# Last stage of an attention and expert layer: the fourth picks added by VectorE and GpSimd instead of TensorE, a norm chain of three-operand forms, norm groups of 4, 4, 4, 3, 1

## The chip, the cores and the metric

One core of a Trainium2 chip runs the whole program. The metric is device microseconds, the median of several executions. Engines are named as in the profile: PE is TensorE's matmul, PEld its weight load, DVE is VectorE, ACT is ScalarE, POOL is GpSimd, SP is SyncE, which here issues DMAs. A row of the profile names the line of the kernel (L1086), the operation, the written and read tiles, the shape and the count.

## What is computed

The input is 16 batches of 512 tokens with 128 features. Two residual layers follow each other, and each adds the layer norm of what it computes. The first is a causal weighted mean with two projections. The second is a mixture of 16 experts, of which every token takes the best 4. Only the end of the second matters here:

```python
x = x + _layernorm(_L0_ffn_ref(_layernorm(x), ...))
# inside _L0_ffn_ref:
topv, topi = jax.lax.top_k(logits, TOP_K)              # 4 of 16
w = jax.nn.softmax(topv, axis=-1)
sel = jnp.take_along_axis(exp_out, topi[..., None], axis=2)
fused = jnp.sum(w[..., None] * sel, axis=2)            # sum of 4 picks
# _layernorm: (x - mean) / sqrt(var + 1e-5)
```

## The kernel before

The work has three stages. The first runs over the 16 batches: attention part, routing, and the rows scattered to DRAM by expert. The second runs over tiles of 256 rows, each of one expert. Its results, already weighted, go to a DRAM tensor `expert_out` that holds four rows ("picks") for each token. The third stage, the one that the change touches, runs over the 16 batches again. The tile `R` already holds each token's weighted expert biases, and `X` the residual input. The order on each engine is written out by hand, with semaphores between the engines.

- SP (L516 to L528) loads the four picks of each token of a batch, 1 MB, into one of eleven buffers `picks` (these lie over tiles of earlier stages, so that the profile names them rows_all, outs, spare, W1S and W2S). Batches 11 to 15 reuse the buffers of batches 0 to 4, and wait on `summed`, which says that PE has read them. Behind the sixteen loads the same queue issues the sixteen stores of `X`, each after `added`.
- PE (L1079 to L1087) sums the four picks of a batch in PSUM: for each pick a matmul of the identity with 128x512 f32, which the trace records as two passes. The sums of four batches fit (`psS`), so batch b waits for `z_ready` of batch b-4.
- DVE (L1501 to L1517) adds `R` to the sum of a batch (L1507) and takes its statistics (L1510, four bn_stats). After each norm group it runs the chain of `norm_steps` (L102 to L131): small operations on one number for each token, most of which need the one before. They give a scale and a shift, by an integer first guess and three Newton steps for 1/sqrt. The groups are `NORM_GROUPS`, here 4, 4, 4, 2, 1, 1 batches. `norm_steps` is called once more, at the start of the kernel (L1106).
- ACT (L831 to L839) applies scale and shift to the four tiles of each batch.
- POOL (L588 to L594) adds the result to `X` (`add_x`), after it has issued the last transfers of stage two.

Of the kernel before, what the change touches and what calls it, by code (L numbers as in the profile page):

```python
# [5 lines left out]
ALU = mybir.AluOpType  # L6
# [9 lines left out]
D = 128  # L16
NB, T = 16, 512
# [42 lines left out]


PICKS = BT * K * D
NORM_GROUPS = ((0, 4), (4, 4), (8, 4), (12, 2), (14, 1), (15, 1))


class Signal:
# [36 lines left out]
def norm_steps(v, c, stats, rstd, nmr, scr, last, shift=None):  # L103

    me, m2e, mo, m2o = stats[:, :, 1], stats[:, :, 2], stats[:, :, 4], stats[:, :, 5]
    total, diff, q, var, y, a = (scr[:, k] for k in range(6))
    v.wait_ge(c.sem, c.now())
    v.tensor_tensor(total, me, mo, ALU.add).then_inc(c.sem, c.step())
    v.tensor_tensor(diff, me, mo, ALU.subtract).then_inc(c.sem, c.step())
    v.tensor_tensor(q, m2e, m2o, ALU.add).then_inc(c.sem, c.step())  # L110
    v.wait_ge(c.sem, c.now())
    v.tensor_scalar(q, q, 1.0 / D, EPS, ALU.mult, ALU.add).then_inc(c.sem, c.step())
    v.tensor_tensor(diff, diff, diff, ALU.mult).then_inc(c.sem, c.step())
    v.wait_ge(c.sem, c.now())
    v.scalar_tensor_tensor(var, diff, 0.25, q, ALU.mult, ALU.add).then_inc(c.sem, c.step())
    v.wait_ge(c.sem, c.now())
    v.tensor_scalar(y.bitcast(I32), var.bitcast(I32), -0.5, float(0x5F3759DF), ALU.mult, ALU.add).then_inc(c.sem, c.step())
    for n in range(3):
        v.wait_ge(c.sem, c.now())
        v.tensor_tensor(a, y, y, ALU.mult).then_inc(c.sem, c.step())  # L120
        v.wait_ge(c.sem, c.now())
        v.scalar_tensor_tensor(a, a, -0.5, var, ALU.mult, ALU.mult).then_inc(c.sem, c.step())
        v.wait_ge(c.sem, c.now())
        v.scalar_tensor_tensor(rstd if n == 2 else y, a, 1.5, y, ALU.add, ALU.mult).then_inc(c.sem, c.step())
    v.wait_ge(c.sem, c.now())
    if shift is None:
        v.scalar_tensor_tensor(nmr, total, -0.5, rstd, ALU.mult, ALU.mult).then_inc(last, 1)
    else:
        v.scalar_tensor_tensor(nmr, total, -0.5, rstd, ALU.mult, ALU.mult).then_inc(c.sem, c.step())
        v.wait_ge(c.sem, c.now())  # L130
        v.tensor_tensor(nmr, nmr, shift, ALU.add).then_inc(last, 1)  # L131


NORM_STEPS = 17


def build(nc, x, W1, b1, w2, b2, Wc, bc, keys, fw1, fb1, fw2, fb2, rw, rb, out):
# [7 lines left out]
    with ExitStack() as ctx:  # L145
# [20 lines left out]
        with ExitStack() as work:  # L166
# [244 lines left out]
            groups_set = sem("groups_set")  # L411
            picks_in = [sem(f"picks_in{i}") for i in range(len(picks))]
            summed = sem("summed")
            z_ready = sem("z_ready")
            z_steps = sem("z_steps")
            ln4_ready = sem("ln4_ready")
# [39 lines left out]
            with nc.Block() as block:  # L456
                @block.sync
                def _(sp):
                    def load_x(q):
                        at = slice(X_CUTS[q], X_CUTS[q + 1])  # L460
                        sp.dma_start(X[:, at, :], x_tiles[:, at, :]).then_inc(x_in[q], 16)

                    load_x(0)
                    load_x(1)
                    for m in range(GROUPS):
                        e = slice(2 * m, 2 * m + 2)
                        sp.dma_start(raw1[:, e].rearrange("p e (c d) -> p e c d", c=FC), w1_src[:, e]).then_inc(raw_in[m], 16)
                        sp.dma_start(raw2[:, e], w2_src[:, e, :]).then_inc(raw_in[m], 16)
                        if m == 3:
                            load_x(2)  # L470
                    load_x(3)
                    load_x(4)

                    def load(n, h, q):
                        sp.wait_ge(turned.sem, turned.free(n, GROUP))
                        sp.wait_ge(match_ready.sem, match_ready.free(n, GROUP))
                        at = sp.value_load(tile_tab[0:1, 1, bass.ds(n, 1)], min_val=0, max_val=E * REGION)
                        sp.dma_start(rows2[q][:], dispatch[bass.ds(at, SLOTS), :].rearrange("(h p) w -> p h w", p=P))\
                          .then_inc(rows_in[q], 16)

                    def pad(at):
                        sp.dma_start(dispatch[bass.ds(at, SLOTS), :].rearrange("(h p) w -> p h w", p=P), blank[:])\
                          .then_inc(padded, 16)

                    sp.wait_ge(tab_ready, 1)
                    for b in range(FULL_AT[0] + 1):
                        landed(sp, b)
                    at_turn = full_tiles(FULL_AT[0]) // TURN
                    for k in range(TURN):
                        load(*tile(0, k))  # L490
                    sp.wait_ge(pads_at, 1)
                    pad(E * REGION)
                    for e in range(E):
                        load(*tile(1 + e // TURN, e % TURN))
                        pad(sp.value_load(pad_at[0:1, e:e + 1], min_val=e * REGION, max_val=e * REGION + TOKENS))
                    with sp.Fori(1 + E // TURN, at_turn) as t:
                        for k in range(TURN):
                            load(*tile(t, k))
                    for b in FULL_AT[1:]:
                        landed(sp, b)  # L500
                        if b == FULL_AT[-1]:
                            break
                        for k in range(TURN):
                            load(*tile(at_turn, k))
                        at_turn += 1
                        assert at_turn * TURN <= full_tiles(b)
                    sp.wait_ge(padded, 16 * (E + 1))
                    with sp.Fori(at_turn, TILES // TURN) as t:
                        for k in range(TURN):
                            load(*tile(t, k))  # L510


                    sp.wait_ge(groups_set, 1)
                    used = sp.value_load(all_groups[0:1, 0:1], min_val=TOKENS * K // SLOTS // GROUP, max_val=TILES // GROUP)
                    for q in range(GROUP):
                        sp.wait_ge(returned[q], used * 32)  # L516
                    for b in range(NB):
                        if b == EARLY:
                            sp.wait_ge(up_psum.sem, up_psum.done(TILES - 1, 1))
                        elif b == EARLY + 4:  # L520
                            sp.wait_ge(down_psum.sem, down_psum.done(TILES - 1))
                        elif b >= len(picks):
                            sp.wait_ge(summed, b - len(picks) + 1)
                        sp.dma_start(picks[picks_of(b)], expert_tiles[:, b * BT:(b + 1) * BT]).then_inc(picks_in[picks_of(b)], 16)
                    for b in range(NB):
                        sp.wait_ge(added, b + 1)
                        sp.dma_start(out_tiles[:, b * BT:(b + 1) * BT, :], X[:, b * BT:(b + 1) * BT, :]).then_inc(stored, 16)
                    sp.wait_ge(stored, 16 * NB)  # L528

                @block.gpsimd  # L530
                def _(pool):
# [53 lines left out]
                    with pool.Fori(n // TURN, TILES // TURN) as t:  # L585
                        for k in range(TURN):
                            send(*tile(t, k))

                    def add_x(b):
                        pool.wait_ge(zn_ready, b + 1)  # L590
                        at = slice(b * BT, (b + 1) * BT)
                        pool.tensor_tensor(X[:, at, :], X[:, at, :], R[:, at, :], ALU.add).then_inc(added, 1)

                    for b in range(NB):  # L594
                        add_x(b)
                    for q in range(GROUP):
                        pool.wait_ge(returned[q], 32 * (TILES // GROUP))
# [245 lines left out]
                def _(pe):  # L843
# [237 lines left out]
                    for b in range(NB):  # L1081
                        picked_up(pe, b)
                        if b >= 4:
                            pe.wait_ge(z_ready, b - 3)
                        for k in range(K):
                            ins = pe.matmul(psS[b % 4], ident[:], picks[picks_of(b)][:, :, k, :], start=(k == 0), stop=(k == K - 1))  # L1086
                        ins.then_inc(summed, 1)  # L1087

                @block.vector
                def _(v):  # L1090
# [408 lines left out]
                        split_and_choose(*tile(LAST, k))  # L1499

                    v.wait_ge(b2_ready, NB)  # L1501
                    c = Chain(z_steps, 0, 0)
                    for g, (b0, count) in enumerate(NORM_GROUPS):
                        for b in range(b0, b0 + count):
                            at = slice(b * BT, (b + 1) * BT)
                            v.wait_ge(summed, b + 1)
                            v.tensor_tensor(R[:, at, :], psS[b % 4], R[:, at, :], ALU.add).then_inc(z_ready, 1)  # L1507
                            v.wait_ge(z_ready, b + 1)
# [37 lines left out]
```

## Time and profile before

| | us |
|---|---|
| median of 3 runs | 883.23 (882.79 to 886.16) |
| the profiled execution | 888.41 |
| its span, first to last instruction | 886.5 |

| engine | busy us | share of the span |
|---|---|---|
| PE | 755.3 | 85% |
| DVE | 721.6 | 81% |
| ACT | 601.6 | 68% |
| POOL | 580.3 | 65% |

The busy shares are means over three stages with different limits. The last stage takes the span from about 805 us on. A start time in a row is counted from the start of the span. Brackets at the end of a timeline row give the engine's idle time before the instruction and what ended it. Where a timeline merges instructions (x4), the duration is that of the whole group; instructions may overlap a little.

### The profile page before, as it was taken

The numbers are of one execution on the slowest core, as the hardware profiler recorded it, in microseconds if no ns is written. First come the engines' busy times: TensorE is split into PE (matmuls) and PEld (weight loads), VectorE is DVE, ScalarE is ACT, GpSimd is POOL, SyncE is SP. The second block draws the span as 40 slices with busy tenths as digits, with TensorE's granted clock in tenths as the row PEclk, the third lists the DMA queues.
The fourth block names the chain that finished last, engine by engine and source line by source line (L and its number), as shares of the span: only waits on it lengthen the run. The fifth ranks groups of instructions, "written<-read, shape, count | busy, mean of one in ns | idle before, by whom it ended". The sixth has DMA issues, their size and how long they took to land.

```text
span 886.5 us, 27125 instructions
## 1 busy us (share of the span) xinstructions
PE 755.3 (85%) x7025; PEld 581.2 (66%) x7026; DVE 721.6 (81%) x2549; ACT 601.6 (68%) x1507; POOL 580.3 (65%) x581
## 2 busy tenths in 40 slices
PE   4888888888888644999999999999999999989980
PEld 1565555555555432888888888888888889875430
DVE  5358888888888864999998898999899999974774
ACT  4645555555655431988988889888888899871451
POOL 2004777777777777777777777777777766663342
PEclk9998998899889755999999999999999999999995
DMA  9900111111111113444332333333332322248931
GB/s 270 309 3 34 58 61 58 57 58 61 58 58 61 58 57 97 141 145 128 98 97 93 97 97 97 98 95 95 98 95 94 99 90 74 76 163 315 349 95 47
DMA packets 92378, 93.83 MB, mean 106 GB/s; under 512 B 13073, under 2 KB 72058, under 8 KB 92328
## 3 DMA queue, kind: packets, MB, share of 16 engines
q1 hardware_dynamic: 74080, 57.31, 21.6%
q0 software_dynamic: 17568, 35.77, 11.0%
q8 instruction: 16, 0.26, 0.1%
q10 hardware_dynamic: 680, 0.22, 0.1%
q14 instruction: 34, 0.28, 0.1%
HBM read 50.87 MB, written 44.45 MB: 108 GB/s over the span
## 4 chain that ended last, share of the span: by engine, by line
PE 58%; DVE 17%; issue 9%; ACT 8%; DMA 3%; POOL 3%; ACTq 1%; DVEq 0%; SPq 0%; POOLq 0%
PE psU L1033 7%; PE bank L914 7%; PE psU L1035 6%; PE psU L1034 6%; PE bank L1049 6%; PE bank L1051 5%; PE bank L1053 5%; PE bank L1086 3%; PE bank L1017 3%; PE psU L1086 2%; PE bank L939 2%; DVE outs L1221 2%; POOL expert_out L566 2%; ACT outs L696 2%; DMA expert_out<-xproj,back 2%
## 5 line engine op out<-in xcount | busy, mean ns | idle before, releaser
L566 POOL DMA_INDIRECT expert_out<-xproj,back x288 | 300.3, 1043 | 103.3 <-issue 80.9
L558 POOL DMA_INDIRECT dispatch<-rows_all,place x256 | 254.1, 992 | 99.8 <-issue 77.8
L1049 PE MATMUL bank<-W2S,hT 128*128 x1152 | 159.0, 220 | 4.9 <-issue 2.1
L1033 PE MATMUL psU<-xT,W1S 128*128 128x256 f16 x576 | 158.6, 275 | 3.8 <-issue 1.6
L1051 PE MATMUL bank<-W2S,hT 128*128 x1152 | 159.1, 220 | 0.0
L1053 PE MATMUL bank<-W2S,wctx 128*128 x1152 | 158.6, 219 | 0.0
L1034 PE MATMUL psU<-xT,W1S 128*128 128x256 f16 x576 | 158.0, 274 | 0.0
L1035 PE MATMUL psU<-xT,W1S 128*128 128x256 f16 x576 | 157.9, 274 | 0.0
L790 ACT ACTIVATE xn<-psU,b1T,unscale 128x256 f32<-128x256 f32 x288 | 139.3, 564 | 25.6 <-DVE wctx L1464 10.6
L790 ACT ACTIVATE xT<-psU,b1T,unscale 128x256 f32<-128x256 f32 x288 | 139.4, 563 | 17.4 <-issue 8.0
L1464 DVE SCALAR_TENSOR_TENSOR wctx<-xn,scales,hT 128x512 f16<-128x512 f32 x144 | 108.2, 752 | 5.1
L1464 DVE SCALAR_TENSOR_TENSOR wctx<-xT,scales,hT 128x512 f16<-128x512 f32 x144 | 108.2, 751 | 5.1
L1049 PEld LDWEIGHTS bank<-W2S,hT 128*128 128x128 f16 x1152 | 88.8, 98 | 17.6 <-issue 11.1
L806 ACT ACTIVATE xproj<-bank,meta 128x128 f32<-128x128 f32 x288 | 91.3, 379 | 5.8 <-PE bank L1053 5.8
L1053 PEld LDWEIGHTS bank<-W2S,wctx 128*128 128x128 f16 x1152 | 88.3, 98 | 0.0
L1051 PEld LDWEIGHTS bank<-W2S,hT 128*128 128x128 f16 x1152 | 85.2, 98 | 0.7
L1462 DVE TENSOR_SCALAR hT<-xn,scales 128x512 f16<-128x512 f32 x144 | 75.9, 527 | 7.0 <-ACT xn L790 3.5
L1462 DVE TENSOR_SCALAR hT<-xT,scales 128x512 f16<-128x512 f32 x144 | 70.5, 489 | 2.8 <-PE bank L1053 2.7
L1033 PEld LDWEIGHTS psU<-xT,W1S 128*128 x576 | 56.1, 97 | 25.0 <-issue 11.0
L798 ACT ACTIVATE xT<-bank 128x256 f32<-128x256 f32 x144 | 57.7, 401 | 21.2 <-PE bank L1017 20.1
L1017 PE MATMUL bank<-ident,rows 128*128 128x128 f16 x576 | 56.5, 221 | 18.2 <-issue 11.1
L1035 PEld LDWEIGHTS psU<-xT,W1S 128*128 x576 | 56.6, 98 | 7.5
(272 smaller groups left out, 1344.6 us busy)
## 6 DMA issues: line engine op xcount, KB each, us to landing
rows<-dispatch SPq DMA_DIRECT2D x144, 144.0 KB
W1S<-expert_out SPq DMA_DIRECT2D x6, 1024.0 KB, 13.2
expert_out<-xproj,back POOLq DMA_INDIRECT x288
W1S<-in_L_ffn_w_dram SPq DMA_DIRECT2D x8, 512.0 KB, 7.1
W2S<-in_L_ffn_w_dram SPq DMA_DIRECT2D x8, 512.0 KB, 8.7
dispatch<-rows_all,place POOLq DMA_INDIRECT x256, 2.3
W2S<-expert_out SPq DMA_DIRECT2D x4, 1024.0 KB, 14.6
out_dram<-X SPq DMA_DIRECT2D x16, 256.0 KB, 2.3
```

The costliest lines, as they stand in the source:

```text
L558: pool.indirect_dma_start(dispatch[:, :], bass.IndirectOffsetOnAxis(ap=place[u][:, j * K + k:j * K + k + 1], axis=0), rows[u][:, j, :], No ...
L566: pool.indirect_dma_start(expert_out[:, :], bass.IndirectOffsetOnAxis(ap=back[q][:, s:s + 1], axis=0), y[q][:, s, :], None, bounds_check=l ...
L790: ins = act.activation(act_h[u][:, cc, :], psU[u][:, cc, :], ACT.Gelu, bias=b1T[:, bass.ds(e * FC + cc, 1)], scale=unscale[:, 0:1])
L806: ins = act.activation(y[q][:, s, :], psY[s][:, 0:D], ACT.Copy, scale=meta[q][:, 2 * s + 1:2 * s + 2])
L1033: pe.matmul(psU[u][:, cc, :], wh, hi, start=True, stop=False)
L1034: pe.matmul(psU[u][:, cc, :], wh, lo, start=False, stop=False)
L1035: ins = pe.matmul(psU[u][:, cc, :], wl, hi, start=False, stop=True)
L1049: pe.matmul(psY[s][:, 0:D], h_hi[u][:, cc, rows_of[s]], wh, start=(cc == 0), stop=False)
L1051: pe.matmul(psY[s][:, 0:D], h_hi[u][:, cc, rows_of[s]], wl, start=False, stop=False)
L1053: ins = pe.matmul(psY[s][:, 0:D], h_lo[u][:, cc, rows_of[s]], wh, start=False, stop=(cc == FC - 1))
L1462: v.tensor_scalar(h_hi[u][:, s, :], act_h[u][:, s, :], scales[:, 2:3], None, ALU.mult).then_inc(c.sem, c.step())
L1464: v.scalar_tensor_tensor(h_lo[u][:, s, :], act_h[u][:, s, :], scales[:, 2:3], h_hi[u][:, s, :], ALU.mult, ALU.subtract).then_inc(h_ready.s ...
```

## The change

Four edits, all in the last stage except that `norm_steps` is shared with the one early call.

1. For batches 0, 1 and 4 to 15 PE sums three picks instead of four. The fourth pick is added to `R`: for batches 0 and 1 by a tensor_tensor of DVE ahead of its loop, for batches 4 to 15 by a tensor_tensor of POOL. Batches 2 and 3 stay as they were. DVE's L1507 waits for that addition.
2. POOL's order is written out: fourth picks of batches 4 to 7, then the adds to `X` of batches 0 to 7 in turn with the fourth picks of 8 to 15, then the adds to `X` of batches 8 to 15. SP's reloads of buffers wait, besides `summed`, for the addition of the fourth pick.
3. `norm_steps` uses scalar_tensor_tensor in place of every tensor_tensor. The epsilon goes into an earlier operation, and the three Newton steps (nine operations) become a longer first step (four) and one Newton step (three). 18 operations become 15. One tensor_scalar stays, the integer first guess.
4. `NORM_GROUPS` becomes 4, 4, 4, 3, 1.

```diff
-NORM_GROUPS = ((0, 4), (4, 4), (8, 4), (12, 2), (14, 1), (15, 1))
+NORM_GROUPS = ((0, 4), (4, 4), (8, 4), (12, 3), (15, 1))
+FOURTH_V = (0, 1)
+FOURTH_POOL = tuple(range(4, NB))
@@ norm_steps
-    v.tensor_tensor(total, me, mo, ALU.add).then_inc(c.sem, c.step())
-    v.tensor_tensor(diff, me, mo, ALU.subtract).then_inc(c.sem, c.step())
-    v.tensor_tensor(q, m2e, m2o, ALU.add).then_inc(c.sem, c.step())
+    v.scalar_tensor_tensor(total, me, 1.0, mo, ALU.mult, ALU.add).then_inc(c.sem, c.step())
+    v.scalar_tensor_tensor(diff, me, 1.0, mo, ALU.mult, ALU.subtract).then_inc(c.sem, c.step())
+    v.scalar_tensor_tensor(q, m2e, D * EPS, m2o, ALU.add, ALU.add).then_inc(c.sem, c.step())
     v.wait_ge(c.sem, c.now())
-    v.tensor_scalar(q, q, 1.0 / D, EPS, ALU.mult, ALU.add).then_inc(c.sem, c.step())
-    v.tensor_tensor(diff, diff, diff, ALU.mult).then_inc(c.sem, c.step())
+    v.scalar_tensor_tensor(diff, diff, 0.25, diff, ALU.mult, ALU.mult).then_inc(c.sem, c.step())
     v.wait_ge(c.sem, c.now())
-    v.scalar_tensor_tensor(var, diff, 0.25, q, ALU.mult, ALU.add).then_inc(c.sem, c.step())
+    v.scalar_tensor_tensor(var, q, 1.0 / D, diff, ALU.mult, ALU.add).then_inc(c.sem, c.step())
...
-    for n in range(3):
-        v.wait_ge(c.sem, c.now())
-        v.tensor_tensor(a, y, y, ALU.mult).then_inc(c.sem, c.step())
-        v.wait_ge(c.sem, c.now())
-        v.scalar_tensor_tensor(a, a, -0.5, var, ALU.mult, ALU.mult).then_inc(c.sem, c.step())
-        v.wait_ge(c.sem, c.now())
-        v.scalar_tensor_tensor(rstd if n == 2 else y, a, 1.5, y, ALU.add, ALU.mult).then_inc(c.sem, c.step())
+    v.scalar_tensor_tensor(a, y, 1.0, y, ALU.mult, ALU.mult).then_inc(c.sem, c.step())
+    v.wait_ge(c.sem, c.now())
+    v.scalar_tensor_tensor(a, a, 1.0, var, ALU.mult, ALU.mult).then_inc(c.sem, c.step())
+    v.wait_ge(c.sem, c.now())
+    v.scalar_tensor_tensor(a, a, -10.0 / 3.0, a, ALU.add, ALU.mult).then_inc(c.sem, c.step())
+    v.wait_ge(c.sem, c.now())
+    v.scalar_tensor_tensor(y, a, 5.0, y, ALU.add, ALU.mult).then_inc(c.sem, c.step())
...
@@ SP, before each reload of a buffer
                             sp.wait_ge(summed, b - len(picks) + 1)
+                            if b - len(picks) in FOURTH_V:
+                                sp.wait_ge(fourth_v, FOURTH_V.index(b - len(picks)) + 1)
+                            if b - len(picks) in FOURTH_POOL:
+                                sp.wait_ge(fourth_pool, FOURTH_POOL.index(b - len(picks)) + 1)
@@ POOL
+                    def add_fourth(b):
+                        picked_up(pool, b)
+                        at = slice(b * BT, (b + 1) * BT)
+                        pool.tensor_tensor(R[:, at, :], R[:, at, :], picks[picks_of(b)][:, :, K - 1, :], ALU.add).then_inc(fourth_pool, 1)
+
...
-                    for b in range(NB):
+                    pool.wait_ge(b2_ready, NB)
+                    for b in range(4, 8):
+                        add_fourth(b)
+                    for b in range(4):
+                        add_x(b)
+                        add_fourth(b + 8)
+                    for b in range(4, 8):
+                        add_fourth(b + 8)
+                        add_x(b)
+                    for b in range(8, NB):
                         add_x(b)
@@ PE
-                        for k in range(K):
-                            ins = pe.matmul(psS[b % 4], ident[:], picks[picks_of(b)][:, :, k, :], start=(k == 0), stop=(k == K - 1))
+                        parts = K - 1 if b in FOURTH_V or b in FOURTH_POOL else K
+                        for k in range(parts):
+                            ins = pe.matmul(psS[b % 4], ident[:], picks[picks_of(b)][:, :, k, :], start=(k == 0), stop=(k == parts - 1))
@@ DVE
                     v.wait_ge(b2_ready, NB)
+                    for n, b in enumerate(FOURTH_V):
+                        at = slice(b * BT, (b + 1) * BT)
+                        picked_up(v, b)
+                        v.tensor_tensor(R[:, at, :], R[:, at, :], picks[picks_of(b)][:, :, K - 1, :], ALU.add).then_inc(fourth_v, 1)
```

## Rows read from the trace of the kernel before

**Rows 1.** Chain that ended last, in time: start us, us, engine, tile, line.

```profile
805.92 6.92 PE bank L1086 x16
812.84 6.87 PE psU L1086 x16
...
847.17 6.88 PE bank L1086 x16
854.08 0.70 DVE R L1507
...
871.78 4.37 issue
876.19 1.26 POOL X L592
```

**Rows 2.** Windows: length, busy us (count) of PE PEld DVE ACT POOL, PEclk, DMA, GB/s.

```profile
820.00:830.00 10.00, 10.00 (x25) 4.51 (x24) 7.25 (x33) 5.21 (x14) 2.94 (x3) 1.00 1.05 387
...
840.00:850.00 10.00, 10.00 (x24) 4.39 (x23) 5.67 (x22) 4.79 (x13) 5.08 (x4) 1.00 0.41 118
```

**Rows 3.** Timeline of DVE, first group: start us, us, instruction, [idle before].

```profile
809.51 0.69 DVE L1507 TENSOR_TENSOR R<-bank,R 128x512 f32<-128x512 f32 x1 [5.47 <-PE bank L1086]
...
819.74 0.69 DVE L1507 TENSOR_TENSOR R<-psU,R 128x512 f32<-128x512 f32 x1 [1.84 <-PE psU L1086]
820.47 0.87 DVE L1510 BATCH_NORM_STATS2 zstats<-R 128x6 f32<-128x128 f32 x4
821.38 0.19 DVE L108 TENSOR_TENSOR zscr<-zstats 128x16 f32<-128x16 f32 x1
...
824.38 0.17 DVE L129 SCALAR_TENSOR_TENSOR ln<-zscr,ln 128x16 f32<-128x16 f32 x1
824.59 0.17 DVE L131 TENSOR_TENSOR ln<-ln,nmr 128x16 f32<-128x16 f32 x1
824.68 0.68 DVE L1507 TENSOR_TENSOR R<-bank,R 128x512 f32<-128x512 f32 x1
```

**Rows 4.** Timeline of the start, unfiltered: the early call of the chain.

```profile
9.43 1.65 ACT L633 ACTIVATE xn<-X,ln_pre 128x128 f32<-128x128 f32 x4 [1.67 <-DVE ln_pre L127]
...
11.57 0.45 PE L846 MATMUL bank<-ident,spare 128*128 128x128 f32 x1 [11.57 <-DMA bc<-in_L_attn_bc_dram]
```

**Rows 5.** SP's queue, last pick load; then the DMA issues around 825 us, to landing.

```profile
825.37 2.58 SPq L524 DMA_DIRECT2D W1S<-expert_out  x1
...
W1S<-expert_out SPq DMA_DIRECT2D x2, 1024.0 KB, 14.3
```

**Rows 6.** Timelines of ACT and POOL, first group.

```profile
824.79 6.26 ACT L838 ACTIVATE R<-R,ln 128x128 f32<-128x128 f32 x16 [18.22 <-DVE ln L131]
...
826.53 1.27 POOL L592 TENSOR_TENSOR X<-X,R 128x512 f32<-128x512 f32 x1 [16.26 <-ACT R L838]
828.06 1.27 POOL L592 TENSOR_TENSOR X<-X,R 128x512 f32<-128x512 f32 x1 [0.26 <-ACT R L838]
```

**Rows 7.** Timeline of POOL at the start: two instructions back to back.

```profile
2.27 0.29 POOL L541 TENSOR_SCALAR_AFFINE_SELECT upto<-upto 128x128 f32<-128x128 f32 x1
2.51 0.52 POOL L543 MEMSET spare<- 64x512 f32 x1
```

**Rows 8.** Timelines of POOL and DVE: instructions of DVE that meet an addition of POOL.

```profile
854.06 1.27 POOL L592 TENSOR_TENSOR X<-X,R 128x512 f32<-128x512 f32 x1 [7.92 <-ACT R L838]
...
854.08 0.69 DVE L1507 TENSOR_TENSOR R<-bank,R 128x512 f32<-128x512 f32 x1 [0.27 <-PE bank L1086]
...
858.46 0.17 DVE L115 SCALAR_TENSOR_TENSOR zscr<-zscr 128x8 f32<-128x8 f32 x1
...
858.68 1.28 POOL L592 TENSOR_TENSOR X<-X,R 128x512 f32<-128x512 f32 x1 [0.28 <-ACT R L838]
858.87 1.11 DVE L120 TENSOR_TENSOR zscr<-zscr 128x8 f32<-128x8 f32 x1
...
865.28 1.26 POOL L592 TENSOR_TENSOR X<-X,R 128x512 f32<-128x512 f32 x1 [0.24 <-ACT R L838]
...
865.36 1.21 DVE L117 TENSOR_SCALAR zscr<-zscr 128x4 int32<-128x4 int32 x1
```

**Rows 9.** Groups by line and form: name, shapes, count, busy us, mean ns.

```profile
L1464 DVE SCALAR_TENSOR_TENSOR wctx<-xn,scales,hT 128x512 f16<-128x512 f32 x144 | 108.2, 752 | 5.1
...
L1302 DVE SCALAR_TENSOR_TENSOR W1S<-bank,scales,W1S 128x512 f16<-128x512 f32 x16 | 11.9, 745 | 0.0
```

More of the change, by code:

```diff
@@ new lines, in norm_steps @@
+    v.scalar_tensor_tensor(a, y, 1.0, y, ALU.mult, ALU.mult).then_inc(c.sem, c.step())
[3 more added lines that the diff above has]
+    v.scalar_tensor_tensor(a, a, -10.0 / 3.0, a, ALU.add, ALU.mult).then_inc(c.sem, c.step())
+    v.wait_ge(c.sem, c.now())
+    v.scalar_tensor_tensor(y, a, 5.0, y, ALU.add, ALU.mult).then_inc(c.sem, c.step())
+    v.wait_ge(c.sem, c.now())
+    v.scalar_tensor_tensor(a, y, 1.0, y, ALU.mult, ALU.mult).then_inc(c.sem, c.step())
@@ L125, in norm_steps @@
+    v.wait_ge(c.sem, c.now())
+    v.scalar_tensor_tensor(a, a, -27.0 / 1024.0, var, ALU.mult, ALU.mult).then_inc(c.sem, c.step())
+    v.wait_ge(c.sem, c.now())
+    v.scalar_tensor_tensor(rstd, a, 9.0 / 16.0, y, ALU.add, ALU.mult).then_inc(c.sem, c.step())
     v.wait_ge(c.sem, c.now())
@@ L130, in norm_steps @@
         v.wait_ge(c.sem, c.now())
-        v.tensor_tensor(nmr, nmr, shift, ALU.add).then_inc(last, 1)
-NORM_STEPS = 17
+        v.scalar_tensor_tensor(nmr, nmr, 1.0, shift, ALU.mult, ALU.add).then_inc(last, 1)
 def build(nc, x, W1, b1, w2, b2, Wc, bc, keys, fw1, fb1, fw2, fb2, rw, rb, out):
@@ L413, in build @@
             summed = sem("summed")
+            fourth_v = sem("fourth_v")
+            fourth_pool = sem("fourth_pool")
             z_ready = sem("z_ready")
@@ L1505, in _ @@
                             at = slice(b * BT, (b + 1) * BT)
+                            if b in FOURTH_V:
+                                v.wait_ge(fourth_v, FOURTH_V.index(b) + 1)
+                            if b in FOURTH_POOL:
+                                v.wait_ge(fourth_pool, FOURTH_POOL.index(b) + 1)
                             v.wait_ge(summed, b + 1)
```

## The prediction

> **What bounds the kernel now.** I read the chain that ended last first, then windows of the last stage, then its timeline engine by engine. In the chain [rows 1] the last stage is PE alone from 805.92 to 854.08 us: seven pieces of 16 passes, 6.87 us each. A batch has four picks and eight passes, so 3.43 us, and a pick costs 0.86 us. From 854.08 on the chain is DVE, then ACT and POOL; the last addition of POOL ends at 877.45, and 9.05 us follow it to the end of the span (the last store and the closing), which no edit touches. The windows [rows 2] confirm PE: busy 10.00 of 10 us at granted clock 1.00, while DVE has 5.67 to 7.25. They also show the DMA engines full (share 1.05, 387 GB/s) in one window and at 0.41 in the other, so the loads end while PE still has batches to sum. DVE follows PE: an addition to `R` and its statistics take 1.64 us (819.74 to 821.38), a chain of 18 operations 3.30 us (821.38 to 824.68) [rows 3].
>
> **PE.** Fourteen batches lose one pick, 14 x 0.86 = 12.0 us. DVE's first addition to `R` begins at 809.51 now [rows 3], and will at 808.65. Batch 1 follows 2.58 us later (six passes), batches 2 and 3 after 3.43 each, so batch 3 is ready at 818.1. The twelve others come at 2.58: batch 7 at 828.4, 11 at 838.7, 14 at 846.4, 15 at 849.0.
>
> **The chain.** A dependent step costs 0.21 us (824.38 to 824.59) [rows 3], and one that needs nothing new about 0.1. The new chain has 13 dependent positions for 15, and one independent operation less: 3.30 - 0.42 - 0.08 = 2.80 us. I take it for the small groups too, where it is a little long. The early call saves as much, and it is worth nothing: ACT's work after it ends at 9.43 + 1.65 = 11.08, and PE waits for a DMA until 11.57 [rows 4]. That DMA is the cover; without it 0.5 us would be gained.
>
> **DVE's two fourth picks.** They stand ahead of the loop, where DVE idles 5.47 us [rows 3]; PE starts on batch 0 at 805.92 [rows 1], so its picks are there by then. Two operations of the size of L1507 cost 1.4 us, 2.5 at the price of a held one. Both fit in the 4.6 us that are left, so nothing. Cover gone, they would cost 1.4.
>
> **Groups.** The end before has a chain for two, one and one batches. The new end is batches 12 to 14, a chain, batch 15, a chain: one chain fewer, and the last one starts after PE's last batch either way.
>
> **SP's new waits.** Behind them stand the later loads and all stores. The reload for batch 15 waits for POOL's fourth pick of batch 4. POOL is idle from 810.3 (16.26 us before 826.53 [rows 6]), so it can add that pick well before PE has summed the batch (820.7). The last load is issued at 825.37 and lands some 14.3 us later, at 839.7 [rows 5]. PE wants it at 846.4; POOL, for which it is the fifteenth addition of the row of 24 below, at 824.4 + 14 x 1.22 = 841.5 at the earliest. So the loads keep 6.7 us of reserve for PE and 1.8 for POOL: cost nothing, and if PE's reserve were gone, the end would move one for one.
>
> **The path through PE and DVE.** Batch 14 ready 846.4, + 1.64 + 2.80 (chain) + 1.64 (batch 15) + 2.80 = 855.3. From a chain's end to POOL's addition of its first batch take 1.85 us (824.68 to 826.53) [rows 3, 6], and 1.27 for the addition: 858.5, or 19.0 us earlier than 877.45. DVE's own work is as long: batch 11 ready 838.7 + 1.64 + 2.80 + 3 x 1.64 = 848.1, the time at which batch 14 is done too. So PE and DVE tie, and any delay of DVE's chains counts from group 2 on.
>
> **What POOL does to DVE.** A tensor_tensor of DVE between SBUF tiles that starts inside an addition of POOL ends with it [rows 8] (858.87 + 1.11 = 859.98 against 858.68 + 1.28 = 859.96). So does the integer tensor_scalar L117 (1.21 instead of 0.17). The addition L1507, with one input in PSUM, isn't held (0.69 at 854.08). L117 stays a tensor_scalar. With POOL busy most of the time it waits between nothing and 1.1 us in each of the chains of groups 2, 3 and 4: 0 to 3.3 us, half of it likely, 1.5. That gives 860.0.
>
> **Whether scalar_tensor_tensor waits too** is shown by no row: none of them starts inside an addition of POOL (the nearest, 858.46, ends just before one). Lower bound: never held, cost 0. Upper bound: held like the tensor_tensor. The nearest rows: the form takes as long with both inputs in SBUF (752 ns) as with one in PSUM (745) [rows 9], which is no sign of a second resource, though no proof. And holding goes by form, since a tensor_scalar with a single input is held [rows 8]. I take not held, at odds that they leave wide. The Trainium skill's page "SBUF — State Buffer", section "Who interferes with whom", speaks against it: a VectorE instruction with two SBUF inputs contends with a GpSimd instruction that reads SBUF. By that page the second case below is the result; the trace agrees for tensor_tensor (1.11 us at 858.87) and has no row for the other form.
>
> **POOL's own path.** It has 12 more additions. Its first `add_x` comes at 818.1 + 1.64 + 2.80 + 1.85 = 824.4, and 24 additions stand from there on (16 to `X`, the fourth picks of 8 to 15; those of 4 to 7 are done before, while POOL is idle). Each is 1.27 long. How far apart they run isn't shown: 1.53 us now [rows 6], but now each waits for ACT, whose batches come at that pace; unheld instructions overlap by 0.05 [rows 7]. So between 1.22 and 1.54 us, end between 853.7 and 861.0. I take 1.4, in between, as the new ones start with their waits met: 857.8, below DVE's path. The dearer end would set the end at 861.0.
>
> **Sum.** Latest of the paths: 860.0 by DVE with its waits, up to 861.0 by POOL; I take 860.25, so 17.2 us are gained. For the profiled execution: 888.41 (1.9 us more than the span) to 871.2. For the median, 5.2 us below it, 883.2 - 17.2 = 866.0. Own range: 19.2 gained (no wait, chains 0.1 shorter each) to 14.5 (861.0 by POOL, and 1.9 for additions held a little by DVE): 864.0 to 868.7.
>
> **Rivals.**
> - *Scalar_tensor_tensor is held.* Three steps pass for one addition of POOL (858.46 to 858.87) [rows 8]. 13 positions then take 13/3 x 1.54 = 6.7 us instead of 2.8. Four chains lose 15.6 us if each meets additions all the way; group 1 has 0.9 of reserve, and POOL runs dry in the later ones, as its next additions wait for these very chains. I take 10 us: 7 gained, 876.2, between 873 and 880. For: the pair of held forms [rows 8]. Against: the equal durations [rows 9].
> - *POOL's additions become the bound, slower.* Mechanism: reading the picks at a stride, or being held by DVE's own instructions, stretches an addition. From 824.4 to 877.45 there are 53.1 us for 24: at 2.21 us each the gain is gone. At twice 1.27 they take 61.0, end 885.4, 891.1 in all. For: nothing longer than 1.30 us occurs. Against: sixteen additions at 1.26 to 1.30 beside statistics and additions of DVE.
> - *Only partly stretched,* 1.8 to 2.0 us each, by the same mechanism: 867.6 to 872.4 for the end, 873 to 878 in all.
> - *The loads come late* by over 6 us, as SP's new waits hold the queue: each further us costs one; to undo everything, 23.
>
> **Chances.** Forecast 0.70; held scalar_tensor_tensor 0.20; partly stretched or late loads 0.06; slower 0.04. The range from 863.9 to 877.5 takes in nearly all of the first, most of the second. A measurement of this kernel tells about 0.5%, 4.4 us, from no change, so faster means under 878.8: 0.70 + 0.17 + 0.03 = 0.90; same 0.06; slower 0.04.
>
> **What would show it.** PE: three picks in six passes, the last pass at about 848.9. DVE: chains at 2.8 us, all steps 0.17 except L117 beside POOL. If scalar_tensor_tensors of 0.5 to 1.3 us stand inside POOL's additions, the first rival holds. POOL: additions of 1.27 us, and their distance. SP: last load landed before 841. Wrong would be: fourth picks of over 2 us, PE idle between batches, or an idle DVE in the third group.

## The result, and the profile after

| | kernel before | changed kernel |
|---|---|---|
| median, 20 runs each on the same chips | 886.16 us | 882.25 us |
| ratio after / before | | 0.9955, 95% interval 0.9937 to 0.9972 |
| profiled execution, span | 888.41, 886.5 | 880.86, 879.1 |

The change gained 4 us, not 17. (The 883.23 us ahead of the prediction were three runs; with twenty, the kernel before stands at 886.16, so the ratio is what counts.) The last stage began at different times in the two profiled executions, 805.75 and 802.02 us. I therefore measure it by itself, from PE's first pass on the picks to the end of POOL's last addition: 71.7 us before (805.75 to 877.45), 68.0 after (802.02 to 870.01). The difference, 3.7 us, is the measured gain. The 9.1 us behind the last addition are unchanged. The rows are PE's first before, then PE's first and POOL's last after:

```profile
805.75 3.65 PE L1086 MATMUL bank<-rows_all,ident 128*128 128x512 f32 x8
...
802.02 2.79 PE L1116 MATMUL bank<-rows_all,ident 128*128 128x512 f32 x6
...
868.75 1.26 POOL L612 TENSOR_TENSOR X<-X,R 128x512 f32<-128x512 f32 x1 [2.96 <-ACT R L867]
```

The windows, in the columns of [rows 2]:

```profile
820.00:830.00 10.00, 10.00 (x25) 4.40 (x24) 9.52 (x32) 6.26 (x16) 6.53 (x6) 1.00 1.05 387
830.00:840.00 10.00, 6.47 (x16) 2.70 (x15) 9.52 (x22) 2.32 (x7) 6.32 (x6) 0.98 0.72 241
840.00:850.00 10.00, 10.00 (x21) 4.24 (x20) 9.45 (x28) 3.94 (x11) 8.03 (x7) 0.85 0.36 106
```

DVE is now at 9.5 of 10 us in each window, where [rows 2] have 7.25 and 5.67, and PE falls to 6.47 in the middle one. The chain that ended last, start and duration, says the same. PE carries it to 814.27 only; from there on it is DVE, with pieces of 1.2 us on the small operations of the norm chain:

```profile
807.39 6.88 PE psU L1116 x16
814.29 0.70 DVE R L1545
815.02 0.88 DVE zstats L1548 x4
815.92 0.19 DVE zscr L113
816.34 1.22 DVE zscr L117
817.59 1.21 DVE zscr L119
818.82 1.20 DVE zscr L121
820.04 1.20 DVE zscr L124
```

Compare [rows 1], where PE carried it to 854.08. The timeline of DVE and POOL, unfiltered but for PE's rows left out, shows what holds DVE. This is the second group's chain:

```profile
828.93 0.72 DVE L113 SCALAR_TENSOR_TENSOR zscr<-zstats 128x16 f32<-128x16 f32 x1
...
829.57 1.26 POOL L612 TENSOR_TENSOR X<-X,R 128x512 f32<-128x512 f32 x1
829.58 1.30 DVE L114 SCALAR_TENSOR_TENSOR zscr<-zstats 128x16 f32<-128x16 f32 x1
830.79 1.27 POOL L607 TENSOR_TENSOR R<-R,W2S 128x512 f32<-128x512 f32 x1
830.80 1.30 DVE L115 SCALAR_TENSOR_TENSOR zscr<-zstats 128x16 f32<-128x16 f32 x1
832.01 1.26 POOL L612 TENSOR_TENSOR X<-X,R 128x512 f32<-128x512 f32 x1
...
832.13 1.18 DVE L117 SCALAR_TENSOR_TENSOR zscr<-zscr 128x16 f32<-128x16 f32 x1
833.24 1.27 POOL L607 TENSOR_TENSOR R<-R,rows_all 128x512 f32<-128x512 f32 x1
833.35 1.19 DVE L119 SCALAR_TENSOR_TENSOR zscr<-zscr 128x16 f32<-128x16 f32 x1
834.46 1.26 POOL L607 TENSOR_TENSOR R<-R,outs 128x512 f32<-128x512 f32 x1
834.57 1.18 DVE L121 TENSOR_SCALAR zscr<-zscr 128x16 int32<-128x16 int32 x1
835.79 0.17 DVE L124 SCALAR_TENSOR_TENSOR zscr<-zscr 128x16 f32<-128x16 f32 x1
```

A scalar_tensor_tensor that starts inside an addition of POOL ends with it: L117 at 832.13 + 1.18 = 833.31, POOL's addition at 832.01 + 1.26 = 833.27. In the five chains 19 steps are held so. One that starts inside an addition is not: it begins at 861.45, 0.01 us behind the start of an addition, and takes 0.16. POOL's next addition begins 1.22 us after the last one, 0.03 to 0.05 before that one ends, so one step of DVE passes for one addition. When POOL runs out of work (it waits for ACT, and ACT for this chain) the steps fall back to 0.17. The five chains take 6.9, 8.6, 6.5, 4.6 and 5.7 us, each from its first step to DVE's next instruction, the last one to its own end. The chains of [rows 3] took 3.3.

PE's idle time follows from it. Batch 12 must wait until DVE has emptied batch 8's sum. And POOL's first addition comes late, which [rows 6] could not show. From the timelines of PE and of POOL:

```profile
838.39 4.23 PE L1116 MATMUL bank<-outs,ident 128*128 128x512 f32 x6 [3.53 <-DVE R L1545]
...
805.94 0.98 POOL L581 DMA_INDIRECT expert_out<-xproj,back  x1 [0.30 <-issue]
816.26 3.70 POOL L607 TENSOR_TENSOR R<-R,W1S 128x512 f32<-128x512 f32 x3 [9.35 <-issue]
```

After that idle time PE needs 4.23 us for six passes instead of 2.74, since its granted clock is at the lower of its two levels for a while. In windows of 2 us, the one with the least:

```profile
840.00:842.00 2.00, 2.00 (x4) 0.86 (x3) 1.97 (x9) 2.00 (x7) 2.00 (x3) 0.50 0.21 59
```

It costs nothing, as DVE takes batch 12's sum at 850.27 only.

### The profile page after: what moved, and what is told of

The parts are those of the page before. It is cut to its first block, busy times and chain, and to the rows that moved or that the text cites. A ratio compares the mean times of both kernels' runs of the same rounds, so it can differ in the third digit from the quotient of the medians.

```text
span 879.1 us, 27064 instructions
## 1 busy us (share of the span) xinstructions
PE 739.8 (84%) x6997; PEld 573.1 (65%) x6998; DVE 730.2 (83%) x2515; ACT 602.3 (69%) x1507; POOL 594.7 (68%) x593
## 4 chain that ended last, share of the span: by engine, by line
PE 50%; DVE 22%; issue 11%; ACT 9%; POOL 3%; DMA 3%; ACTq 1%; DVEq 0%; SPq 0%; POOLq 0%
PE bank L943 6%; PE psU L1062 6%; PE psU L1064 5%; PE psU L1063 5%; PE bank L1078 5%; PE bank L1080 5%; PE bank L1082 5%; PE bank L1046 3%; POOL expert_out L581 3%; PE bank L968 2%; DMA expert_out<-xproj,back 2%; DVE outs L1251 2%; ACT outs L725 2%; DVE hT L1492 2%; ACT xT L819 2%
```

## The experiments

Theory H: every DVE instruction with both inputs in SBUF stands still while POOL adds, whatever its form, and as POOL's additions run back to back, a chain advances one step per addition. What TensorE saves by the fourth picks DVE loses in its chains. (R1 to R10 are the rivals that the expectations name.) The rivals here are that the form matters, that the loss has another source (PE's sums, the loads, POOL's late start), and that the gain came from the fourth picks. Ratios are against the kernel before, on the same chip; "stage" is the measure above, in the profiled execution. It is one execution, and the ratio rests on four to twenty, so that the two can differ by some us.

| kernel | ratio, interval | median, that of before | stage | chains |
|---|---|---|---|---|
| before | 1 | 886.16 | 71.7 | 3.3 3.3 3.3 6.1 5.1 4.1 |
| changed | 0.9955, 0.9937 to 0.9972 | 882.25, 886.16 | 68.0 | 6.9 8.6 6.5 4.6 5.7 |
| e1, PE sums four | 0.9925, 0.9899 to 0.9951 | 881.48, 887.53 | 66.7 | 2.8 2.8 2.8 2.8 5.7 |
| e2, tensor_tensor again | 0.9932, 0.9908 to 0.9956 | 881.46, 887.53 | 68.2 | 7.1 8.6 6.5 4.6 5.7 |
| e3, POOL's fourth picks left out | 0.9802, 0.9775 to 0.9829 | 870.49, 887.53 | 58.1 | 2.8 3.7 3.7 4.6 5.7 |
| e4, one input in PSUM | 0.9788, 0.9764 to 0.9812 | 869.64, 887.53 | 54.0 | 3.4 3.4 3.4 3.3 3.2 |
| e5, e4 with four picks on PE | 0.9898, 0.9868 to 0.9928 | 877.82, 887.36 | 64.7 | 3.4 3.4 3.4 3.3 3.2 |
| e6, memsets for fourth picks | 0.9852, 0.9819 to 0.9885 | 874.47, 887.36 | 60.3 | 2.8 5.2 4.9 4.6 5.7 |
| e7, a quarter of the loads from batch 3 on | 0.9950, 0.9931 to 0.9969 | 883.08, 887.36 | 67.3 | 6.4 8.6 6.5 4.6 5.5 |
| e8, e4 and batches 2, 3 on DVE | 0.9777, 0.9754 to 0.9800 | 867.62, 887.36 | 52.3 | 3.4 3.4 3.4 3.3 3.2 |
| e9, groups alone | 0.9960, 0.9937 to 0.9982 | 882.12, 886.25 | 68.1 | 3.3 3.3 3.3 3.8 6.1 |
| e10, fourth picks alone | 1.0030, 1.0007 to 1.0054 | 889.25, 886.25 | 74.7 | 7.4 9.2 7.0 6.1 5.0 4.1 |

### What each part is worth

**e10**, the first edit alone, with the old chain and the old groups:

```diff
-NORM_GROUPS = ((0, 4), (4, 4), (8, 4), (12, 3), (15, 1))
+NORM_GROUPS = ((0, 4), (4, 4), (8, 4), (12, 2), (14, 1), (15, 1))
+# norm_steps as in the kernel before
```

> The kernel before with the first edit alone: fourth picks on VectorE and GpSimd, old chain, old groups. Theory H: the chains of the first three groups, 3.3 us before, are held by the fourth picks' additions to 7 to 9 us each, 13 us in all, against the 12 us that TensorE saves: 2 to 4 us slower than the kernel before. Rival R10 (the edit brings its 12 us minus little): 6 us or more faster than the kernel before.

It is slower than the kernel before, by 3.0 us in the medians (the interval goes from 0.6 to 4.8) and 3.0 in the stage; R10 is out. PE gave 12 us back, and the chains of three groups took them: 7.4, 9.2 and 7.0 us for 3.3 each, with 4, 6 and 4 held steps.

**e9**, the groups alone:

```diff
-NORM_GROUPS = ((0, 4), (4, 4), (8, 4), (12, 2), (14, 1), (15, 1))
+NORM_GROUPS = ((0, 4), (4, 4), (8, 4), (12, 3), (15, 1))
```

> The kernel before with the new groups alone (4, 4, 4, 3, 1). Theory H, by the rows of the traces so far: the last four batches had three chains of 6.1, 5.1 and 4.1 us, and have two now, each met by additions to X; the end comes 3 to 4 us earlier than before. Rival R9 (the groups bring nothing, the gain of e1 comes from the shorter chain): within 1 us of the kernel before.

The ratio, 0.9960, is 3.5 us (1.6 to 5.6 by the interval), and the stage is 3.6 us shorter: nearly as much as the whole change gains. R9 is out.

**e1**, groups and chain without the fourth picks:

```diff
-FOURTH_V = (0, 1)
-FOURTH_POOL = tuple(range(4, NB))
+FOURTH_V = ()
+FOURTH_POOL = ()
```

> The changed kernel without its first edit: TensorE sums all four picks of every batch, and neither VectorE nor GpSimd adds a fourth pick. New chain, new groups. Theory H (any VectorE instruction with both inputs in SBUF stands still while GpSimd adds, and GpSimd's additions run back to back, so that one step of the chain passes per addition): only the additions to X are left on GpSimd, which meet the chains of the last two groups alone. Chains of 2.8, 2.8, 2.8, 3 and 5.5 us, TensorE again 3.43 us a batch and never idle, end within 2 us of the changed kernel (some 1 us earlier): the fourth picks bought nothing. Rival R1 (the fourth picks did bring most of the 4 us, the chains' holds came from elsewhere): 8 to 12 us slower than the changed kernel.

0.9925 against 0.9955 for the changed kernel, and 1.3 us less in the stage; the intervals overlap, so that e1 is not shown to be faster, but R1 is out. The measured 4 us of the change are those of the groups and of the shorter chain. Its main edit brought nothing.

### Whether the form matters

**e2**, tensor_tensor again in six places, as:

```diff
-    v.scalar_tensor_tensor(a, y, 1.0, y, ALU.mult, ALU.mult).then_inc(c.sem, c.step())
+    v.tensor_tensor(a, y, y, ALU.mult).then_inc(c.sem, c.step())
```

> The changed kernel with tensor_tensor again in place of the six scalar_tensor_tensors that only multiply by 1.0 (same 15 steps, same values). Theory H: the form makes no difference, both are held alike: within 1 us of the changed kernel, chains of 6.9, 8.6, 6.5, 4.6 and 5.6 us as in it. Rival R2 (the three-operand form is held less than the two-operand one): chains longer by over 1 us each, 5 us or more slower.

The chains are the same to 0.2 us, and so is the stage. DVE's timeline in the second group has both forms, held alike:

```profile
830.45 1.30 DVE L114 TENSOR_TENSOR zscr<-zstats 128x16 f32<-128x16 f32 x1
831.67 1.30 DVE L115 SCALAR_TENSOR_TENSOR zscr<-zstats 128x16 f32<-128x16 f32 x1
```

So the three-operand form buys nothing; R2 is out.

### Whether it is POOL's additions

**e3**, POOL's twelve additions left out, so that the output lacks these picks:

```diff
-                        pool.tensor_tensor(R[:, at, :], R[:, at, :], picks[picks_of(b)][:, :, K - 1, :], ALU.add).then_inc(fourth_pool, 1)
+                        pool.sem_inc(fourth_pool, 1)
```

> The changed kernel in which GpSimd leaves out its twelve additions of a fourth pick (the output lacks these picks); TensorE still sums three. All waits and their order stay. Theory H: the first three chains take 2.8 to 3.1 us, the last two 4.7 and 5.5 as now; TensorE is not idle; 10 to 11 us faster than the changed kernel. Rival R3 (VectorE is held by something else, or TensorE's shorter sums alone do not carry to the end): under 4 us faster.

The stage is 9.9 us shorter and the ratio 1.5% lower than the changed kernel's, and PE runs without a gap. By the ratio that is 13.6 us, more than the 10 to 11 expected. The second and third chain missed their expectation too, with 3.7 us: in each the first step meets an addition to `X`. The row of the second:

```profile
828.36 1.07 DVE L113 SCALAR_TENSOR_TENSOR zscr<-zstats 128x16 f32<-128x16 f32 x1
```

What TensorE saves does reach the end once the additions are gone; R3 is out.

**e6**, memsets in their place, which only write (the output lacks these picks again):

```diff
-                        pool.tensor_tensor(R[:, at, :], R[:, at, :], picks[picks_of(b)][:, :, K - 1, :], ALU.add).then_inc(fourth_pool, 1)
+                        if b == 4:
+                            pool.wait_ge(summed, 1)
+                        else:
+                            pool.wait_ge(fourth_pool, FOURTH_POOL.index(b))
+                        pool.memset(hT_2[:], 1.0).then_inc(fourth_pool, 1)
```

> The changed kernel in which each of GpSimd's twelve additions of a fourth pick is a memset of 1024 elements on a tile that is no longer used (the output lacks these picks); it writes SBUF and reads none of it. Theory W (VectorE's second input and GpSimd's reads share a path, writes do not matter): scalar_tensor_tensors that meet a memset take 0.17 to 0.18 us; only the integer tensor_scalar might be held; the first three chains take 2.8 to 4 us; as fast as e3, 10 to 11 us faster than the changed kernel. Rival R6 (whatever GpSimd executes holds such a step): chains of 5 us and more in the first three groups and a time within 5 us of the changed kernel.

The timeline of POOL and DVE in the second group settles what holds what:

```profile
826.71 1.31 DVE L115 SCALAR_TENSOR_TENSOR zscr<-zstats 128x16 f32<-128x16 f32 x1
826.72 1.25 POOL L616 TENSOR_TENSOR X<-X,R 128x512 f32<-128x512 f32 x1
827.92 0.94 POOL L611 MEMSET hT<- 128x1024 f32 x1
828.05 0.17 DVE L117 SCALAR_TENSOR_TENSOR zscr<-zscr 128x16 f32<-128x16 f32 x1
828.26 0.17 DVE L119 SCALAR_TENSOR_TENSOR zscr<-zscr 128x16 f32<-128x16 f32 x1
828.47 0.42 DVE L121 TENSOR_SCALAR zscr<-zscr 128x16 int32<-128x16 int32 x1
828.83 1.25 POOL L616 TENSOR_TENSOR X<-X,R 128x512 f32<-128x512 f32 x1
828.93 1.19 DVE L124 SCALAR_TENSOR_TENSOR zscr<-zscr 128x16 f32<-128x16 f32 x1
```

Two scalar_tensor_tensors pass inside the memset in 0.17 us. The tensor_scalar behind them does not: it ends at 828.89, the memset at 828.86. L115 and L124 meet additions to `X` and are held as ever. So a step with two SBUF inputs waits for a POOL instruction that reads, and the tensor_scalar for one that only writes too. R6 is out. The Trainium skill's page "SBUF — State Buffer", section "Who interferes with whom", says that a VectorE instruction with two SBUF inputs contends with a GpSimd instruction that reads SBUF, not with one that only writes it. The trace agrees (0.17 us inside the memset, 1.19 inside the addition). The same section says that a VectorE instruction in a two-port mode contends with GpSimd, and that a tensor_scalar can enter such a mode. The held tensor_scalar (0.42 us) fits that; that it ran in such a mode no run shows. The time missed its expectation: 0.9852, which is 9.1 us below the changed kernel and 4.4 us above e3 (7.7 and 2.2 us by the stage). In the trace the reason is the chains of the second and third group, 5.2 and 4.9 us. The memsets stand between the additions to `X` and push them into the chain; I had expected additions only in the last two.

**e4**, the other way round: POOL's additions stay, and DVE's inputs move. A step reads one input from SBUF and one from PSUM (in a bank that the last stage leaves free). A value that is multiplied by itself is written twice, once in each memory, which makes 21 steps.

```diff
+    v.tensor_copy(ends, stats[:, :, 4]).then_inc(c.sem, c.step())       # SBUF to PSUM
+    v.tensor_copy(extra, stats[:, :, 5]).then_inc(c.sem, c.step())
...
+    stt(diff, me, 1.0, ends, ALU.mult, ALU.subtract).then_inc(c.sem, c.step())
+    stt(diff_p, me, 1.0, ends, ALU.mult, ALU.subtract).then_inc(c.sem, c.step())
...
+    stt(diff, diff, 0.25, diff_p, ALU.mult, ALU.mult).then_inc(c.sem, c.step())
```

> The changed kernel with a chain in which every step of two inputs has one in PSUM and one in SBUF (two copies at the start, values needed in both memories written twice: 21 steps in 14 dependent positions), and the integer guess reads PSUM. GpSimd's fourth picks stay. Theory H: no step but perhaps the two copies is held; chains of 3.6 us plus what PSUM costs, 3.6 to 4.3 us in all five groups; TensorE not idle; 12 to 13 us faster than the changed kernel. Rival R4 (GpSimd's additions hold VectorE whatever it reads): chains of 6 to 10 us, 3 us or more slower than the changed kernel.

The same place in the second group, POOL and DVE:

```profile
829.03 1.26 POOL L661 TENSOR_TENSOR X<-X,R 128x512 f32<-128x512 f32 x1
829.20 0.19 DVE L158 COPY psU<-zstats 128x16 f32<-128x16 f32 x1
829.30 0.18 DVE L159 COPY psU<-zstats 128x16 f32<-128x16 f32 x1
829.51 0.18 DVE L152 SCALAR_TENSOR_TENSOR zscr<-zstats,psU 128x16 f32<-128x16 f32 x1
...
830.25 1.26 POOL L656 TENSOR_TENSOR R<-R,W2S 128x512 f32<-128x512 f32 x1
830.41 0.17 DVE L170 TENSOR_SCALAR zscr<-psU 128x16 int32<-128x16 int32 x1
830.50 0.17 DVE L171 TENSOR_SCALAR psU<-psU 128x16 int32<-128x16 int32 x1
```

Nothing is held, neither the copies into PSUM nor the tensor_scalar out of it, and a step takes 0.17 to 0.19 us, as in SBUF. With 6 steps more, a chain takes 3.2 to 3.4 us, and POOL is busy 10.00 of 10 us in its window beside it:

```profile
830.00:840.00 10.00, 10.00 (x25) 4.43 (x24) 8.70 (x39) 6.27 (x16) 10.00 (x9) 1.00 1.08 371
```

The ratio is 0.9788, 14.8 us below the changed kernel (886.16 x 0.0167), and the stage is 14.0 us shorter; 12 to 13 were expected, as were chains of 3.6 to 4.3 us. R4 is out.

**e5** asks what the fourth picks are worth when nothing is held: e4 with `FOURTH_V = ()` and `FOURTH_POOL = ()`.

> The mixed chain of e4 (one input of each step in PSUM) with the first edit undone: TensorE sums four picks of every batch, nobody else adds one. Theory H: chains 3.5 us and no hold, TensorE busy at 3.43 us a batch to the end as in e1, so 10 to 11 us slower than e4 and 1 to 2 us faster than e1. This is what the fourth picks are worth once nothing is held. Rival R5 (the fourth picks are worth little even without holds, as VectorE's own path was the limit): under 4 us slower than e4.

0.9898 against 0.9788, so 9.7 us (and 10.7 in the stage). The same edit that loses 3 us with the old chain gains 10 with this one; R5 is out.

### POOL's late start

**e7** loads only the fourth pick from batch 3 on, and PE sums it three times (from that batch on the output lacks the first three picks):

```diff
-                        sp.dma_start(picks[picks_of(b)], expert_tiles[:, b * BT:(b + 1) * BT]).then_inc(picks_in[picks_of(b)], 16)
+                        few = slice(0, K) if b < EARLY else slice(K - 1, K)
+                        sp.dma_start(picks[picks_of(b)][:, :, few, :], expert_tiles[:, b * BT:(b + 1) * BT, few, :]).then_inc(picks_in[picks_of(b)], 16)
```

> The changed kernel with a quarter of the load traffic: from batch 3 on only the fourth pick of each token is loaded, and TensorE sums that one three times (other values, same instructions). In the changed kernel GpSimd waits 9.3 us between its last transfer of stage two and its first addition, though batch 4's picks have landed. Theory F (it waits for something that comes by DMA behind the loads, as one instruction packet in that gap suggests): first addition within 2 us of the end of the last transfer, additions of batches 4 to 7 done before the first chain, that chain 2.8 us instead of 6.9, 3 to 5 us faster than the changed kernel. Rival R7 (a fixed cost of GpSimd's change from transfers to arithmetic): still 9 us, first chain 6 to 7 us, same time.

```profile
809.04 0.98 POOL L582 DMA_INDIRECT expert_out<-xproj,back  x1 [0.30 <-issue]
818.24 3.70 POOL L608 TENSOR_TENSOR R<-R,W1S 128x512 f32<-128x512 f32 x3 [8.21 <-issue]
```

Theory F fell. With a quarter of the traffic POOL still waits 8.2 us, after 9.35 in the changed kernel, the first chain takes 6.4 us, and the time is the same (0.9950), near what R7 said. It isn't POOL in general: in e6 its first memset begins at 807.08, while the last transfer is still being shown (806.11 + 0.98). So the wait belongs to the first tensor_tensor after the transfers. POOL's queue has a record of its own ahead of that instruction, here in the changed kernel and in e6:

```profile
L607 POOLq MODIFY_POOL_CONFIG  x2: 54/54/54, 807.0 to 807.0; - x2
L616 POOLq MODIFY_POOL_CONFIG  x2: 12/12/12, 815.4 to 815.4; - x2
```

In the changed kernel the wait begins with it. In e6 it stands behind the first four memsets (the fourth ends at 815.36) and ahead of the first tensor_tensor. So the wait may be the price of that change of configuration; no run changes that alone, and the cause stays open. In the kernel before, POOL's idle 16.26 us [rows 6] would have hidden it.

### A version that beats both

**e8** is e4 with `FOURTH_V = (0, 1, 2, 3)`.

> e4 with the fourth picks of batches 2 and 3 on VectorE too, ahead of its loop, where it idles 3.4 us. TensorE sums three picks of every batch. Theory H: the whole row of batches moves up by two passes of 0.86 us, 1.7 us faster than e4. Rival R8 (another limit, such as GpSimd's late first addition or the loads): no gain over e4.

0.9777, the stage 1.7 us shorter than e4's, as expected; by the ratios alone the two can't be told apart, so that R8 is out by the trace only. Its median is 867.62 us against 887.36. PE carries its chain to 834.05, with 5.15 us for two batches (12 passes):

```profile
828.89 5.16 PE psU L1165 x12
834.14 0.70 DVE R L1594
...
853.97 1.26 POOL X L661
```

## Why the prediction was wrong, point by point

- **PE: right.** Three picks take six passes and 2.58 us. The sums ran at that pace wherever PE was not made to wait. The added idle time, 3.53 us before batch 12, came from DVE.
- **The step that failed: "whether scalar_tensor_tensor waits too", put at no cost.** I took "not held" at 0.70, and the runs show "held": steps of up to 1.30 us for 0.17, and 32.4 us for the five chains where 15.5 were forecast. The sentence on [rows 9] was no evidence: equal durations alone say nothing of a resource that nobody else was using then. And "holding goes by form" joined two different cases of [rows 8]: a tensor_tensor with two inputs in SBUF, and a tensor_scalar, for which one is enough. The form matters only among instructions with one SBUF input (the statistics pass beside an addition, four in 0.87 us at 825.02). e4 shows the tensor_scalar free as soon as it reads PSUM. The Trainium skill's page "SBUF — State Buffer", section "Who interferes with whom", named there, had the result, and 0.20 was too little for it.
- **The first rival had the mechanism right and its size wrong.** It took three steps per addition, at 1.54 us between additions, as in [rows 8]. But there POOL waited for ACT between two additions, and its gap of 0.27 us let the steps through. With work queued, additions come every 1.22 us with no gap, and one step passes. I had that very distance, 1.22 to 1.54, in the paragraph on POOL's own path, and did not carry it over to the rival. It expected 7 us of gain; measured were 4. That is still inside its range of 873 to 880 (883.2 x 0.9955 = 879.2); its loss of 10 us was 13.5.
- **DVE's own path: nearly a tie, right.** That is why every hold counted. Forecast for the stage without holds beyond L117's: 860.25 - 805.75 = 54.5 us. e4, in which nothing is held, took 54.0 with chains of 3.4 us instead of 2.8 plus 1.5 in all for L117.
- **The fourth picks of batches 4 to 7 "while POOL is idle": wrong.** They ran at 816.26 to 821.18, not from about 810, and met the first chain: 6.9 us for 2.8. That is 4.1 us of hold in a chain for which I had counted none.
- **POOL's path: right** that it would not set the end, and its additions took 1.25 to 1.29 us with the picks too; the rival of stretched additions fell.
- **The chain: right.** 2.8 us where nothing meets it (e1). **DVE's two fourth picks: right** for DVE, 0.69 us each in idle time. **The loads: right.** e7, with a quarter of them, is no faster.
- **The groups: right in kind, not priced.** I called it "one chain fewer" and gave no figure. e9 says 3.5 us, nearly the whole measured gain.

The sum, by the stage: 54.5 forecast, 68.0 measured, 13.5 too little. The five chains took 32.4 us where 15.5 were forecast (14.0 and 1.5 for L117), 16.9 more. The other 3.4 us were absorbed. By my estimate from the forecast's own times and the rows, 1.9 of them are the reserve that DVE had against PE: four batches take PE 10.3 us and DVE, with its chain, 2.80 + 4 x 1.64 = 9.36, and this counts for batches 4 to 7 and again for 8 to 11. Another 1.1 come from DVE's pace, as behind PE it takes a batch every 1.50 us (824.32 to 825.82) and not every 1.64. The rest is rounding and the 0.3 us by which my end, 860.25, lay above DVE's path.

## What to carry to other kernels

Work moved to GpSimd isn't free beside VectorE. In these traces a VectorE step with two SBUF inputs that meets a GpSimd addition stops until its end, so a chain of small dependent steps runs at GpSimd's pace, one step per instruction; count the steps that will meet it before counting what the other engine saves. The way out is not another form of instruction but another place for one operand: with one input in PSUM the same chain ran unheld, and the same move went from 3 us lost to 10 us gained. And test the parts alone: a grouping of batches that looked like a detail was worth nearly all that the change measured.

## What the runs showed of the hardware that I had not expected

- Additions of POOL with their waits met run at 1.22 us, each beginning 0.03 to 0.05 us before the one ahead ends. One step of DVE with two SBUF inputs passes for each.
- The first tensor_tensor of POOL behind a run of indirect transfers began 8.2 to 10.1 us after them (8.21 in e7, 9.35 in the changed kernel, 10.12 in e10), a memset at once. The least, 8.21, is that with the light loads.
- Transfers that POOL issues take longer beside additions of DVE, which may be the same hold the other way round. Beside DVE's additions of fourth picks, at 801.12 to 803.63 in e8, two of POOL's issues took 1.37 and 1.50 us; all others of this form behind them took 0.98:

```profile
801.30 1.37 POOL L630 DMA_INDIRECT expert_out<-xproj,back  x1 [0.30 <-issue]
802.98 1.50 POOL L630 DMA_INDIRECT expert_out<-xproj,back  x1 [0.30 <-issue]
804.78 0.98 POOL L630 DMA_INDIRECT expert_out<-xproj,back  x1 [0.30 <-issue]
```

It cost nothing that shows here. The two do not end with DVE's additions, as held steps do, so it is not shown that the cause is the same.
